# Four graph layers on one core: one more key tile masked by GpSimd, the row maxima in eight rows, and scores of two heads released by one clip

## The diff under test

In the third layer key tile 2 of the first seven heads is masked by GpSimd and no longer by a mask matmul. The maxima of a head are turned by one transposition of eight columns into eight rows; VectorE multiplies them, repeated for every tile, by a block of the identity, so that row t holds the maxima of query tile t and zeros elsewhere. Rows 96 to 103 of `stk` are ones. In the first layer each pair of heads waits only for the clip that read its own two banks.

```diff
@@ -39,6 +39,7 @@
 
 TERMS2 = [(0, 0), (0, 1), (1, 0), (0, 2), (2, 0), (1, 1)]
 K2 = len(TERMS2) * DH1
+KM = K2 + NT
 SINK = 40.0
 LEAD = 8
 
@@ -51,7 +52,7 @@
 
 def masked_late(n):
 
-    return n % NT in ((1, 3, 4, 5, 7) if n // NT < H1 - 1 else (1, 3, 5))
+    return n % NT in ((1, 2, 3, 4, 5, 7) if n // NT < H1 - 1 else (1, 3, 5))
 
 
 def made_by(kind, n):
@@ -114,7 +115,7 @@
         ident_b = sb("ident_b", [P, P], BF16)
         neg_ident_b = sb("neg_ident_b", [P, P], BF16)
         ones = sb("ones", [P, H1 * (DH1 + 1)])
-        ones_b = sb("ones_b", [1, N], BF16)
+        ones_b = sb("ones_b", [NT, N], BF16)
         tick = sb("tick", [1, 4])
         act_tick = sb("act_tick", [1, 2])
         pick = sb("pick", [P, 2, DH0])
@@ -394,8 +395,8 @@
                         for side in range(2):
                             if pair[side] == part:
                                 copy_stack(sp, 0, t, DH1, side, part, 0, 0)
-                ones_row.by(sp.dma_start(stk[K2:K2 + 1, :, :],
-                                         ones_b[0:1, :].unsqueeze(1).broadcast_to([1, H1, N])), 16)
+                ones_row.by(sp.dma_start(stk[K2:KM, :, :],
+                                         ones_b[:, :].unsqueeze(1).broadcast_to([NT, H1, N])), 16)
                 for h in range(2, H1):
                     for t, pair in enumerate(TERMS2):
                         for side in range(2):
@@ -1043,7 +1044,11 @@
                 def row_out(h):
 
                     ve.wait_ge(mrow_ps.sem, mrow_ps.at(b, h + 1))
-                    mrow_ready.by(ve.tensor_copy(stq[K2:K2 + 1, h, :], ps[K2:K2 + 1, 4 + h % 2, :].bitcast(BF16)))
+                    turned_max = ps[K2:KM, 4 + h % 2, :].bitcast(BF16)[:, 0:P]
+                    mrow_ready.by(ve.tensor_tensor(
+                        stq[K2:KM, h, :].rearrange("p (t n) -> p t n", n=P),
+                        turned_max.unsqueeze(1).broadcast_to([NT, NT, P]),
+                        ident_b[K2:KM, K2:KM].unsqueeze(2).broadcast_to([NT, NT, P]), ALU.mult))
 
                 def context_out(h):
 
@@ -1247,9 +1252,9 @@
                 def scores0(u):
 
                     c, half = u // 2, u % 2
-                    if u:
-                        pe.wait_ge(clip_ready.sem, clip_ready.at(b, 2 * u))
                     for h in range(H0):
+                        if u and h % 2 == 0:
+                            pe.wait_ge(clip_ready.sem, clip_ready.at(b, 2 * u - 1 + h // 2))
                         rows = slice(h * DH0, (h + 1) * DH0)
                         ins = pe.matmul(ps[:, h, :], qk0[rows, 1, c * P:(c + 1) * P],
                                         qk0[rows, 0, half * HALF:(half + 1) * HALF], start=True, stop=True)
@@ -1430,10 +1435,8 @@
                     pe.wait_ge(nat_used.sem, nat_used.at(b, (h + 1) * 2 * NT))
                     if h >= 2:
                         pe.wait_ge(ctx2_out.sem, ctx2_out.at(b, h - 1))
-                    row = ps[K2:K2 + 1, 4 + h % 2, :].bitcast(BF16)
-                    for it in range(NT):
-                        ins = pe.transpose(row[:, it * P:(it + 1) * P], mneg[:, h % 2, it:it + 1], ident_b[:, :])
-                    mrow_ps.by(ins)
+                    mrow_ps.by(pe.transpose(ps[K2:KM, 4 + h % 2, :].bitcast(BF16)[:, 0:P], mneg[:, h % 2, :],
+                                            ident_b[:, :]))
 
                 def scores2(n, half):
 
@@ -1444,8 +1447,8 @@
                         pe.wait_ge(p2_ready.sem, p2_ready.at(b, n - 1))
                     cols = slice(half * HALF, (half + 1) * HALF)
                     blocked = not masked_late(n)
-                    ins = pe.matmul(ps[:, 2 * (n % 2) + half, :], stk[0:K2 + 1, h, jt * P:(jt + 1) * P],
-                                    stq[0:K2 + 1, h, cols], start=True, stop=not blocked)
+                    ins = pe.matmul(ps[:, 2 * (n % 2) + half, :], stk[0:KM, h, jt * P:(jt + 1) * P],
+                                    stq[0:KM, h, cols], start=True, stop=not blocked)
                     if blocked:
                         ins = pe.matmul(ps[:, 2 * (n % 2) + half, :], neg_ident_b[:, :], block_t[:, jt, cols],
                                         start=False, stop=True)
```

## The computation

```python
# first layer, per head (Dh = 32)
scores = clip(q @ k.T / sqrt(Dh), -10, 10)
scores = where(mask == 0, -10.0, scores)
ctx = softmax(scores) @ v
# third layer, per head (D = 16, H = 8)
scores = einsum('fnhd,fmhd->fhnm', q, k) / sqrt(D)
scores = where(adj > 0, scores, -1e9)
t = einsum('fhnm,fmhd->fnhd', softmax(scores), v)
x = layernorm(x + t)
h = relu(x @ w1 + b1)
x = layernorm(x + h @ w2 + b2)
```

## Baseline

| | |
|---|---|
| measured, median of 3 | 3160.14 us |
| the profiled execution | 3154.98 us, its span 3153.2 us |
| TensorE matmul busy | 2417.7 us, 77% |
| VectorE busy | 2238.6 us, 71% |
| ScalarE busy | 1615.5 us, 51% |
| GpSimd busy | 1553.9 us, 49% |
| mask matmuls, L1450 | 416, 161.5 us, mean 388 ns |
| late masks on GpSimd, L497 | 304, 643.3 us, mean 2134 ns |
| clips of the first layer, L955 | 256, 301.5 us, 84.7 us idle before them |

### Its profile

One profiled execution on the slowest core, in us unless ns is written; L12 is line 12 of the kernel. 1 busy time (PEld: TensorE's weight loads), 2 busy tenths in 40 slices (PEclk: granted clock), 3 DMA queues, 4 the chain that ended last, 5 costly groups with the idle time before them and its releaser, 6 DMA issues.

```text
span 3153.2 us, 46596 instructions
## 1 busy us (share of the span) xinstructions
PE 2417.7 (77%) x14429; PEld 1010.7 (32%) x14429; DVE 2238.6 (71%) x6516; ACT 1615.5 (51%) x1805; POOL 1553.9 (49%) x786
## 2 busy tenths in 40 slices
PE   2778966889668887688776897877968779677895
PEld 1233341333423224232242323423333233422334
DVE  4776758767577775778667686676867768577674
ACT  0573625746356453465445654454645646357361
POOL 1463715647246562465525565354743547356371
PEclk9887988879789898889988898988989889898897
DMA  2021000210002100011001010020100210002100
GB/s 81 1 54 36 7 1 11 51 41 1 8 8 48 41 1 8 14 42 41 1 8 41 18 37 1 8 54 17 25 1 8 54 25 18 1 7 47 34 8 7
DMA packets 55349, 72.16 MB, mean 23 GB/s; under 512 B 15472, under 2 KB 34544, under 8 KB 55088
## 3 DMA queue, kind: packets, MB, share of 16 engines
q1 hardware_dynamic: 52016, 65.78, 9.1%
q10 hardware_dynamic: 3072, 3.15, 0.5%
HBM read 10.03 MB, written 4.19 MB: 5 GB/s over the span
## 4 chain that ended last, share of the span: by engine, by line
issue 37%; POOL 30%; PE 20%; DVE 7%; ACT 4%; POOLq 0%; ACTq 0%; DVEq 0%; DMA 0%
POOL maps L497 15%; PE ps L1554 4%; POOL parts L480 4%; POOL maps L480 3%; PE ps L1207 3%; DVE maps L955 2%; PE ps L1254 2%; PE ps L1216 2%; POOL bufd L464 2%; POOL rstd L448 2%; POOL hn L480 2%; PE ps L1300 1%; PE ps L1268 1%; ACT maps L579 1%; PE ps L1226 1%
## 5 line engine op out<-in xcount | busy, mean ns | idle before, releaser
L497 POOL TENSOR_TENSOR maps<-maps,mask_t 128x1024 f32<-128x1024 f32 x304 | 643.3, 2134 | 234.9 <-ACT maps L653 234.5
L653 ACT ACTIVATE maps<-ps,bias 128x1024 f32<-128x1024 f32 x512 | 565.3, 1113 | 342.0 <-PE ps L1447 249.5
L1017 DVE SCALAR_TENSOR_TENSOR maps<-ps,ew,mask_t 128x1024 f32<-128x1024 f32 x336 | 405.6, 1272 | 34.0 <-PE ps L1317 33.9
L1038 DVE CUSTOM_DVE_ANT_0 junk<-ps,block_n,mhalf 128x512 bf16<-128x512 f32 x512 | 358.0, 747 | 59.5 <-issue 58.6
L1414 PE MATMUL ps<-arena 96*128 96x512 bf16 x896 | 353.3, 400 | 49.1 <-DMA arena<-parts 22.7
L1038 DVE CUSTOM_DVE_ANT_0 junk<-ps,block_n 128x512 bf16<-128x512 f32 x512 | 330.2, 686 | 49.3 <-issue 48.2
L955 DVE SCALAR_TENSOR_TENSOR maps<-ps,nlim_t 128x1024 f32<-128x1024 f32 x256 | 301.5, 1219 | 84.7 <-PE ps L1254 83.5
L1447 PE MATMUL ps<-arena 97*128 97x512 bf16 x1024 | 349.2, 387 | 0.0
L579 ACT ACTIVATE maps<-maps 128x1024 f32<-128x1024 f32 x256 | 269.9, 1057 | 149.2 <-DVE maps L955 144.5
L448 POOL TENSOR_TENSOR rstd<-mv,neg_half 128x4 f32<-128x4 f32 x96 | 95.6, 1010 | 432.7 <-DVE mv L830 432.7
L1467 PE MATMUL ps<-maps,v 128*32 128x512 f32 x2048 | 279.1, 603 | 0.0
(11 more groups left out here) (250 smaller groups left out, 4183.7 us busy)
## 6 DMA issues: line engine op xcount, KB each, us to landing
arena<-gsum SPq DMA_DIRECT2D x56, 512.0 KB, 5.5
arena<-parts SPq DMA_DIRECT2D x672, 32.0 KB, 2.0
maps<-in_adj SPq DMA_DIRECT2D x1, 4096.0 KB, 12.8
xin<-in_x SPq DMA_DIRECT2D x8, 512.0 KB, 3.8
out_x<-xr SPq DMA_DIRECT2D x8, 512.0 KB, 3.2
arena<-parts ACTq DMA_DIRECT2D x96, 32.0 KB, 2.0
wqkv<-in_L_gnn_w_qkv SPq DMA_DIRECT2D x1, 192.0 KB, 4.6
ffn<-in_L_gnn_w SPq DMA_DIRECT2D x2, 64.0 KB, 3.2
```

The source lines that it names most:

```text
L497: gated.by(gp.tensor_tensor(tile, tile, mask_t[:, n % NT, :], ALU.mult))
L653: p2_ready.by(act.activation(maps[:, n % 8, :].rearrange("p (a n) -> p a n", a=2), ps[:, 2 * (n % 2):2 * (n % 2) + 2, :], ACT.Sigmoid, bia ...
L1017: made1_ready.by(ve.scalar_tensor_tensor(made1[:, 2 * (k % RING1) + odd, :], ps[:, 2 * (h % 2):2 * (h % 2) + 2, :].rearrange("p a n -> p ( ...
L1038: nat_used.by(ve.tensor_tensor_reduce(junk[:, k % 3, :], ps[:, 6 + k % 2, :], block_n[:, it, half * HALF:(half + 1) * HALF], -1.0, half_mi ...
```

## Timing with the edit

Slower: a run takes 2.1% more time than it did.

The changed kernel takes 3223.54 us (median of four runs, 3218.43 to 3226.7) against 3159.76 us before: ratio 1.0212, 95% interval 1.0196 to 1.0228, 2.1% slower. The profiled execution took 3223.05 us.

The account below looks back on a forecast made before the run. The third layer's steady loop was taken as held as much by VectorE's row maxima as by TensorE's matmuls. Gains of 8 x (0.7 + 0.2 + 0.3 + 0.2) = 11 us gave 3149 us, range 3127 to 3163.

Parts of the forecast that it names:

- two mask matmuls fewer in that start: Start of the third layer, TensorE slow and ScalarE waiting 1.45 us for it: 0.5 to 0.9 us a batch saved.
- The multiply against the transpositions: Third-layer heads: VectorE's multiply, 1.23 us against a 0.70 us copy, eats 0.4 us of saved transpositions; within 0.1 us a head.
- Two mask matmuls fewer: Third layer's steady loop: removing them gains 0.03 us, not their 0.44 us of streaming, as VectorE's row maxima also hold it.
- GpSimd had room for six masks: Third layer: six masks take 12.8 us of a head's 13.9 us, each still ending before its value matmul is due.
- An earlier start of the first layer's second pair of scores: First layer: frees nothing in the clips' 0.44 us wait for scores; at the ends perhaps 0.3 us a batch.
- The strongest way to the other side: Third layer: multiply costs 0.3 us more a head and nearly full GpSimd delays value matmuls, 3166 us; slower had chance 0.11.

## Afterwards

### Why the prediction was wrong

The forecast was 3149 us, 0.3% faster, the sum of small gains at the clock of the trace before. The kernel became 2.1% slower, 3223.54 us against 3159.76 us.

**Main cause.** TensorE runs at half its clock for longer, above all where the third layer starts. A new wait for VectorE in each head and a longer one for the stacked parts add to it. The new way of a head's maxima is one transposition instead of eight and then a multiply on VectorE instead of a copy. In the start, with TensorE at 1.2 GHz, it leaves TensorE less to do and adds a wait. In a middle batch the start, up to the first late mask of the second head, went from 34.35 us at a granted clock of 0.85 to 41.49 us at 0.67, that is from 10 to 27 us at half clock. Over all eight batches of the two traces the kernel took 68.1 us more: 45.5 us in these starts, 15.1 of which are longer waits for the stacked parts; 8.6 us in the other heads of the third layer; and 14.0 us elsewhere. The unchanged instructions behind the third layer, for one, went from 76.96 us at 0.84 to 79.79 us at 0.81.

The way of the maxima alone, with five masks a head, the first layer as before and the stacks no later, took 3217.27 us against 3145.54 us: 2.2% slower, a loss as large as the whole. Each half of it alone loses too: the multiply alone 2.0% (3209.4 us), the single transposition alone 1.4% (3193.7 us). The plainest case is the multiply in the first head of a batch only. It adds one wait of 0.4 us a batch and cost 21 us. Its starts took 38.0 us at 0.73 in all eight batches, where before three took 37.6 us at 0.73 and five 34.4 us at 0.85. By the Trainium skill, "TensorE: Matmul & The Clock Gate", Part 1, TensorE is throttled by default and its activity releases it; the traces agree, with 0.73 granted in all eight starts where TensorE idles 0.4 us more, and in three of eight before.

Two things stay open. With the single transposition alone the starts are at 0.73 in all eight batches, but whether the missing work does it, or the two waits of 0.18 and 0.21 us that stand in its place, was not told apart. And only 13.8 of the 40.3 us that this trace is longer lie there: the other heads are 12.5 us shorter, and 39.0 us lie in unchanged stretches with a lower clock. That the clock costs this time is measured; why it is lower there is not.

**The clock was taken as given.** The prediction added up durations of the trace before, at the clock of that trace. The trace itself held the warning: in the kernel before, the start of the third layer took 37.6 us at 0.73 in three batches and 34.4 us at 0.85 in five, with the same instructions. The forecast also said that two mask matmuls fewer in that start would save 0.5 to 0.9 us a batch. With the sixth mask alone, the trace has 34.5 us there in every batch, so nothing was saved against the 34.4 us of the better batches before. Ten runs of it lay between 3142.33 and 3219.34 us, four of them at 3188 us: the shortest is as short as the shortest of the kernel before (3142.51 us), and six are much longer, at a lower clock. Less work in the slow stretch was counted as a gain; these runs suggest that it is a risk, though none of the long ones was traced. When nine matmuls a batch whose result nobody reads were added to the changed kernel just ahead of its slow stretch, one run of five took 3173.49 us at a mean clock of 0.879 and three took 3222.39 to 3226.79 us at 0.864 or 0.865: with the same instructions, some 50 us go with the clock.

**The multiply against the transpositions.** They were to cancel within 0.1 us a head and so stood in the sum at nothing, where it measured 0.3 us a head. The multiply's own 1.23 us was sized right, but not what hangs on it. Alone it made a head 14.23 us instead of 13.93, the single transposition alone 13.70, and both together 14.23 again: the multiply stands in TensorE's way whether or not the transpositions are there, since a head's first shifted scores wait for the row that it writes (13.7 us in 48 waits in the changed kernel, none before). Over five heads the changed kernel lost 71.00 - 69.67 = 1.3 us a batch, 8 x 1.3 = 11 us. The multiply in the first head only cost 21 us, through the clock again: 8 waits of 0.4 us are 3 us. The copy moves 1024 columns in 0.70 us and the multiply in 1.23 us. By the Trainium skill, "VectorE: DVE Perf Modes", section "What auto-detection actually checks", the double rate wants every operand 16-bit and with a step of one or minus one, and the broadcast element of the identity has step 0; the trace agrees, with 1.23 us, though no run had such a multiply without that operand.

**The transfer of ones was left out.** It grew from 16 to 128 KB just ahead of the second head's stacks, which came 1.9 us later: TensorE's waits for them went from 22.7 to 37.8 us, 15 us in all. The larger transfer alone cost 0.9% (3179.22 against 3148.75 us). In the changed kernel, bringing it in two parts gave back about a quarter of the loss: the ratio is 1.0163 in place of 1.0212.

**What held.** Two mask matmuls fewer are worth 0.03 us of a head: 13.90 us instead of 13.93 with the mask moved alone. GpSimd had room for six masks of 2.13 us, and waited 1.1 us a head; no value matmul waited for it. An earlier start of the first layer's second pair of scores did not shorten what the clips wait for, 84.7 us before and 84.5 us in the changed kernel. That part alone gave 0.16%, 5.7 us against the forecast 2.4 us; what the rest of the gain is was not followed up.

**The strongest way to the other side** named in the prediction had the multiply's 0.3 us more a head in it, which is what it measured, and 3166 us. Its other half, value matmuls that wait for GpSimd, did not come true. It lacked the clock and the transfer: the kernel lost 64 us and not 6.

What share each part has in the changed kernel can't be told by adding: the parts alone give 0.9, 0.6, 2.0 and 1.4%, which is far more than 2.1% together.

### What to carry to other kernels

Before taking work off TensorE, look at the granted clock of that stretch and not only at whether TensorE bounds it: where it has just come out of a wait and runs at 1.2 GHz, small matmuls may be part of what brings the full clock back, and a short wait added there can cost several times its length: here eight waits of 0.4 us cost 21 us. Compare the same stretch in several iterations of one trace first; where its clock differs with the same instructions, the kernel stands on an edge, and a sum of durations needs a wider range. A copy turned into a two-operand operation with a broadcast element, and a helper transfer that grows eightfold ahead of one that is waited for, each want a row of their own in the sum.

### What the runs showed of the hardware that was not expected

- Seven transpositions fewer a head made each head 0.23 us faster and the kernel 1.4% slower, at a mean granted clock of 0.856 against 0.879 in the trace before. Most of the loss lies in stretches whose instructions were not changed.
- A wait of 0.4 us once a batch cost 21 us over eight batches.
- Nine matmuls in a wait brought the clock to 2.4 GHz in four of eight batches, and it was lost again over waits of 0.43, 0.23 and 0.75 us right behind.
- One program, the kernel before with the sixth mask alone, took 3142 us in some runs at a clock of 0.887 and 3188 us in others at 0.866 to 0.868.
- In several traces the time from one batch's start of the third layer to the next takes few values: before, 385.6 to 385.7 us three times, 382.3 us three times and 378.9 us once; with the single transposition alone, 389.1 us six times; in the changed kernel, 392.5 us six times. There a small loss moved a whole batch by 3 us or more.
